# A two-layer adaLN kernel: another order up to the first scan, and the gate products spread over two tiles

**Profile.** One profiled execution on the slowest core, in us unless ns is written; L12 is line 12 of the kernel. 1 busy time (PEld: TensorE's weight loads), 2 busy tenths in 40 slices (PEclk: granted clock), 3 DMA queues, 4 the chain that ended last, 5 costly groups with the idle time before them and its releaser, 6 DMA issues.

```text
span 369.3 us, 5861 instructions; the slowest of 8 cores (364.5 to 369.3 us)
## 1 busy us (share of the span) xinstructions
PE 328.8 (89%) x2229; PEld 259.4 (70%) x2229; DVE 265.0 (72%) x436; ACT 237.7 (64%) x393; POOL 182.7 (49%) x98
## 2 busy tenths in 40 slices
PE   5699698999999899869989989988887979999895
PEld 1644346988787777757979989976755636777784
DVE  0388525987999999786988999954379637433765
ACT  1585538899999999884999899424337452132321
POOL 1151010699999999789999889801000001000032
PEclk9599989999999999998999999999999999899899
DMA  5930000311011111520241210001999000000000
GB/s 116 293 123 3 0 0 4 120 54 57 34 54 59 57 62 47 175 94 0 55 147 59 55 57 30 0 2 39 299 327 363 21 2 1 0 2 0 2 2 14
DMA packets 10971, 26.11 MB, mean 71 GB/s; under 512 B 2592, under 2 KB 3232, under 8 KB 10176
## 3 DMA queue, kind: packets, MB, share of 16 engines
q1 hardware_dynamic: 10656, 25.72, 22.0%
q10 hardware_dynamic: 288, 0.03, 0.1%
HBM read 25.55 MB, written 0.20 MB: 70 GB/s over the span
## 4 chain that ended last, share of the span: by engine, by line
PE 59%; DVE 17%; ACT 14%; issue 5%; DMA 3%; POOL 1%; POOLq 0%; SPq 0%; DVEq 0%
DVE st_ring L1719 8%; PE ps L699 7%; PE ps L723 7%; ACT sw L1270 4%; ACT dA_ring L1259 4%; PE ps L891 4%; PE ps L587 4%; PE ps L738 3%; PE ps L580 3%; PE ps L1066 3%; DMA wcol<-in_wcol_dram 3%; PE ps L626 2%; PE ps L539 2%; PE ps L697 2%; PE ps L1036 2%
## 5 line engine op out<-in xcount | busy, mean ns | idle before, releaser
L1520 POOL TENSOR_TENSOR st_ring<-st_ring,cbc 128x2048 f32<-128x2048 f32 x31 | 141.3, 4561 | 8.8 <-DVE st_ring L1719 6.7
L1270 ACT ACTIVATE sw<-uT,bct 128x512 f32<-128x512 f32 x120 | 85.4, 712 | 11.8 <-PE ps L699 10.0
L1259 ACT ACTIVATE dA_ring<-dt_,aneg 128x512 f32<-128x512 f32 x128 | 90.4, 710 | 0.0
L699 PE MATMUL ps<-ident,sw 128*128 128x128 f32 x480 | 74.2, 278 | 7.0 <-DVE st_ring L1719 4.9
L1719 DVE TENSOR_TENSOR_SCAN st_ring<-dA_ring,carry,ps 128x512 f32<-128x512 f32 x64 | 77.5, 1266 | 3.6 <-ACT dA_ring L1259 2.1
L1719 DVE TENSOR_TENSOR_SCAN st_ring<-dA_ring,ps 128x512 f32<-128x512 f32 x64 | 73.4, 1203 | 3.3 <-ACT dA_ring L1259 1.2
L723 PE MATMUL ps<-ident,st_ring 128*128 128x128 f32 x512 | 74.5, 274 | 0.2 <-POOL st_ring L1520 0.2
L699 PEld LDWEIGHTS ps<-ident,sw 128*128 128x128 f32 x480 | 54.8, 142 | 14.4 <-DVE st_ring L1719 7.0
L723 PEld LDWEIGHTS ps<-ident,st_ring 128*128 128x128 f32 x512 | 60.2, 143 | 5.3 <-issue 4.2
L1566 POOL TENSOR_TENSOR g<-hT,g 128x512 f16<-128x512 f32 (+1 forms) x6 | 6.7, 1118 | 46.4 <-DVE g L2047 46.4
L1557 POOL TENSOR_TENSOR ks<-kk,wkt 128x512 f32<-128x512 f32 x1 | 1.6, 1576 | 54.1 <-ACT wkt L1398 54.1
(11 more groups left out here) (326 smaller groups left out, 496.9 us busy)
## 6 DMA issues: line engine op xcount, KB each, us to landing
cbc<-c_rows SPq DMA_DIRECT2D x32, 256.0 KB, 3.1
w<-in_w_dram SPq DMA_DIRECT2D x3, 1600.0 KB, 23.4
x<-in_x_dram SPq DMA_DIRECT2D x2, 512.0 KB, 9.9
wmix<-in_win_dram SPq DMA_DIRECT2D x2, 512.0 KB, 11.3
wg<-in_wg_dram SPq DMA_DIRECT2D x1, 1024.0 KB, 9.6
wu<-in_wu_dram SPq DMA_DIRECT2D x1, 1024.0 KB, 12.5
wd<-in_wd_dram SPq DMA_DIRECT2D x1, 1024.0 KB, 15.5
dt_<-in_wcol_dram SPq DMA_DIRECT2D x1, 768.0 KB, 6.3
```

The lines of the kernel that those rows point to most:

```text
L699: last = nc.tensor.transpose(dst, sw[:, k % 2, c, j * P:(j + 1) * P], ident[:])
L1259: A(dA_ring[:, i % (2 * EC), :], dt_[:, j, half(th)], ACT.Exp, scale=aneg[:, n, j:j + 1])\
L1270: ins = A(sw[:, k % 2, c, :], uT[:, th * HC + c, :], ACT.Copy, scale=bct[:, th * HC + c, n:n + 1])
L1520: tt(states, states, over(cbc[:, k % RING, :].unsqueeze(1), [P, EC, HT]), ALU.mult).then_inc(s["cmul_done"], 1)
```

**Old kernel.**

- time, median of 3 runs: 371.84 us (370.08 to 373.15)
- profiled execution: 371.09 us, span of its slowest core 369.3 us
- busy in the span: TensorE 328.8, VectorE 265.0, ScalarE 237.7, GpSimd 182.7 us
- GpSimd's products with C (line 1520): 31, 4561 ns each, 141.3 us
- scans (line 1719): 64 of 1203 ns and 64 of 1266 ns
- busy from 148 to 168 us (20.00 us): TensorE 15.83, VectorE 16.82, ScalarE 16.76, GpSimd 16.80 us
- busy from 168 to 190 us (22.00 us): TensorE 21.21, VectorE 18.34, ScalarE 17.68, GpSimd 21.84 us
- busy from 215 to 234 us (19.00 us): TensorE 19.00, VectorE 18.96, ScalarE 18.56, GpSimd 17.30 us

**Task.**

```python
proj = jnp.einsum('blh,eh->ble', hidden_states, in_proj_w)
h, gate = jnp.split(proj, 2, axis=-1)
h = silu(conv1d(h) + conv_b)                      # 4 taps, causal
ssm = jnp.einsum('ble,pe->blp', h, x_proj_w)
dt, Bp, Cp = jnp.split(ssm, [R, R + N], axis=-1)
dt = softplus(jnp.einsum('blr,er->ble', dt, dt_proj_w) + dt_proj_b)
dA = jnp.exp(dt[..., None] * A)
dBu = (dt * h)[..., None] * Bp[:, :, None, :]
s = s * dA_t + dBu_t                              # over the tokens
y = jnp.einsum('lben,bln->ble', states, Cp) + h * D
y = y * silu(gate)
out = jnp.einsum('ble,he->blh', y, out_proj_w)
```

**Patch.** Before the first scan:
- TensorE runs 32 instead of 14 products with zeros before the modulation's columns, and none between these and the transposes.
- ScalarE normalises two of the four late chunks of the first layernorm, GpSimd the other two; the modulation of the first half comes ahead of the exp of A.
- The late half's input projection runs as one block behind the first low-rank product, the B and C products behind the last; ScalarE copies the low-rank result ahead of the last two silus, loads softplus' table after B and C are copied, and copies C of the first half before the second softplus.

In the loop of tiles:
- Six gate chunks instead of four are projected in the first half. A chunk's two products stand in tiles i and i+1, the tanh in i+2, VectorE's product in i+3 (before: i, i+1, i).
- u's late transposes, y's transposes, the output products and the x updates move to other tiles; an output product's four parts stand in two tiles.
- The skip term starts its bank itself, without a clear.

```diff
-EARLY_GATE = 20, 24, 28, 32
-LATE_U = 40, 44, 48, 52
-LATE_GATE = 66, 70, 74, 78
-EARLY_Y = 83, 86, 89, 92
-EARLY_OUT = 95, 96, 103, 104
-X_TILES = 100, 108
-COLUMNS = 110
+GATE_TILES = 20, 25, 30, 50, 55, 60, 66, 71
+LATE_U = 34, 38, 42, 46
+GATES_BEFORE_U = 3
+EARLY_Y = 82, 85, 88, 91
+EARLY_OUT = 94, 96, 100, 102
+X_TILES = 98, 104
+COLUMNS = 106
...
             pe.wait_ge(s["constants_set"], 4)
-            keep_warm(14, 0)
+            keep_warm(32, 0)
...
             last.then_inc(s["mod_mm"], 1)
-            keep_warm(2, 0)
             pe.wait_ge(s["ld_ident"], 16)
             ln_transpose(0, 0, 0)
...
+            pe.wait_ge(s["hc_ready"], 1)
+            low_rank(0, 0, 4)
             for j in range(EC):
+                late_in_proj(j)
+            for j in range(1, EC):
                 pe.wait_ge(s["hc_ready"], j + 1)
                 last = low_rank(0, j, 4)
-                if j == EC - 1:
-                    last.then_inc(s["x_mm"], 1)
-                if j == 1:
-                    bc_by_tokens(0, 0, 5)
-                if j >= 1:
-                    last = bc_by_tokens(0, j, 5)
-                if j == 0:
-                    late_in_proj(0)
-                    late_in_proj(1)
-                if j == 1:
-                    late_in_proj(2)
-                    late_in_proj(3)
+            last.then_inc(s["x_mm"], 1)
+            for j in range(EC):
+                last = bc_by_tokens(0, j, 5)
             last.then_inc(s["bc_mm"], 1)
...
             early_u(0)
             c_transpose(0, 1)
-            early_u(1)
             pe.wait_ge(s["dtr_ready"], 2)
             for j in range(EC):
                 dt_proj(1, j)
+                if j == 1:
+                    early_u(1)
...
-                clear(c)
                 tokens = slice((th * HC + c) * P, (th * HC + c + 1) * P)
                 for j in range(EC):
-                    mm(ps[:, c, j * P:(j + 1) * P], hc[:, j, tokens], skip[:, j, :], start=False, stop=False)
+                    mm(ps[:, c, j * P:(j + 1) * P], hc[:, j, tokens], skip[:, j, :], start=j == 0, stop=False)
...
+                    elif c == GATES_BEFORE_U:
+                        pe.wait_ge(s["uT_sb"], 2 * EC)
+                    else:
+                        pe.wait_ge(s["gate_out"], c)
+                    gate_proj(c, 0, 7)
+                if i - 1 in GATE_TILES:
+                    gate_proj(GATE_TILES.index(i - 1), 1, 7)
...
+            modulate(0, 0, 0, 0, 1, 0, range(1))
             act.wait_ge(s["ld_alog"], 16)
             then(A(alog[:], alog[:], ACT.Exp))
             then(nc.scalar.mul(aneg[:], alog[:], -1.0))
-            modulate(0, 0, 0, 0, 1, 0, range(1))
             nc.scalar.preload_act_table_set("sqrt_and_others")
-            ln_root(0, 1)
             act.wait_ge(s["ld_small"], 16)
             last_tap(0, 0)
+            ln_root(0, 1)
+            act.wait_ge(s["ln_scale"], 2)
+            for c in range(HC, HC + HC // 2):
+                A(xn[:, c, :], x[:, c, :], ACT.Identity, scale=rs[:, c:c + 1], bias=nmr[:, c:c + 1])\
+                    .then_inc(s["ln_late"], 1)
...
             low_rank_out(0, 4)
+            conv_silu(1, 2)
+            conv_silu(1, 3)
             bc_out(0, 5)
+            nc.scalar.preload_act_table_set("softplus")
             for j in range(EC):
                 softplus(0, j)
             low_rank_out(1, 0)
+            c_out(0, 1)
             for j in range(EC):
                 softplus(1, j)
...
-                if i - 1 in EARLY_GATE:
-                    gate_tanh(EARLY_GATE.index(i - 1))
-                if i - 1 in LATE_GATE:
-                    gate_tanh(HC + LATE_GATE.index(i - 1))
+                if i - 2 in GATE_TILES:
+                    gate_tanh(GATE_TILES.index(i - 2))
...
-                if i in EARLY_GATE:
-                    gate_out(EARLY_GATE.index(i))
-                if i in LATE_GATE:
-                    gate_out(HC + LATE_GATE.index(i))
+                if i - 3 in GATE_TILES:
+                    gate_out(GATE_TILES.index(i - 3))
```

More of the change, by code:

```diff
@@ L302, in adaln_two_layers @@
             "pool_step": "Pool",
-            "constants_set": "Pool: 4 ones, zeros, epsilons; 5 conditioning spread over columns; 9 late chunks of the first layernorm",
+            "constants_set": "Pool: 4 ones, zeros, epsilons; 5 conditioning spread over columns; 7 two late chunks of the first layernorm",
             "c_silu": "Act: silu of the conditioning",
@@ L320, in adaln_two_layers @@
             "ln_early": "Act: an early chunk that Act normalised",
+            "ln_late": "Act: a late chunk of the first layernorm",
             "ln_norm": "DVE: a late chunk normalised, second and third layernorm",
@@ L551, in ln_transpose @@
                 if th and n == 0:
-                    pe.wait_ge(s["constants_set"], 5 + HC)
+                    pe.wait_ge(s["constants_set"], 5 + HC // 2)
+                    pe.wait_ge(s["ln_late"], HC // 2)
                 elif th:
@@ L582, in in_proj, with gate_proj @@
                 last.then_inc(s["in_mm"], 1)
[L585 to L588, removed]
+            def gate_proj(c, k, b):
+                last = mm(ps[:, b, :], hT[:, k, c * P:(c + 1) * P], win[:, k, E:], start=k == 0, stop=k == KC - 1)
+                if k == KC - 1:
+                    last.then_inc(s["in_mm"], 1)
             pe.wait_ge(s["ld_win"], 16)
@@ L732, in y_transpose, with out_proj @@
                 last.then_inc(s["u_T"], 1)
-            def out_proj(c, b):
+            def out_proj(c, b, blocks=range(EC)):
                 pe.wait_ge(s["yT_sb"], c + 1)
-                for j in range(EC):
+                for j in blocks:
                     last = mm(ps[:, b, (c % 2) * D:(c % 2 + 1) * D], hc[:, j, c * P:(c + 1) * P], wo0[:, j, :],
                               start=j == 0, stop=j == EC - 1)
-                last.then_inc(s["out_mm"], 1)
+                if blocks[-1] == EC - 1:
+                    last.then_inc(s["out_mm"], 1)
             added = 0
@@ L750, in _ @@
                     skip_term(0, SKIP.index(i))
-                if i in EARLY_GATE:
[L752 to L755, removed]
+                if i in GATE_TILES:
+                    c = GATE_TILES.index(i)
+                    if c == 0:
                         pe.wait_ge(s["ld_wing"], 16)
                         pe.wait_ge(s["gate_raw"], 1)
-                    gate_proj(c, 7)
+                    elif c == GATES_BEFORE_U:
[5 more added lines that the diff above has]
+                    gate_proj(GATE_TILES.index(i - 1), 1, 7)
                 if i == GATES:
@@ L786, in _ @@
                     else:
-                        pe.wait_ge(s["gate_out"], HC)
+                        pe.wait_ge(s["gate_out"], GATES_BEFORE_U)
                     u_transpose(u_late[j], 7)
-                if i in LATE_GATE:
[L790 to L795, removed]
                 if NS * EC + LAG <= i < NS * EC + LAG + HC:
@@ L812, in _ @@
                         pe.wait_ge(s["x_ready"], 1)
-                    out_proj(c, OUT_BANKS[c // 2])
+                    out_proj(c, OUT_BANKS[c // 2], range(0, 2))
+                if i - 1 in EARLY_OUT:
+                    c = EARLY_OUT.index(i - 1)
+                    out_proj(c, OUT_BANKS[c // 2], range(2, EC))
                 first = FIRST_SUM if i < NS * EC + LAG else NS * EC + LAG + HC - 1
@@ L1196, in _ @@
             then(nc.scalar.mul(aneg[:], alog[:], -1.0))
-            modulate(0, 0, 0, 0, 1, 0, range(1))
             nc.scalar.preload_act_table_set("sqrt_and_others")
-            ln_root(0, 1)
             act.wait_ge(s["ld_small"], 16)
             last_tap(0, 0)
+            ln_root(0, 1)
[3 more added lines that the diff above has]
+                    .then_inc(s["ln_late"], 1)
+            last_tap(0, 1)
+            last_tap(0, 2)
             nc.scalar.preload_act_table_set("silu_and_others")
-            last_tap(0, 1)
             conv_silu(0, 0)
-            last_tap(0, 2)
+            modulate(0, 1, 0, 0, 1, 0)
             last_tap(0, 3)
             conv_silu(0, 1)
-            modulate(0, 1, 0, 0, 1, 0)
+            last_tap(1, 0)
             conv_silu(0, 2)
-            last_tap(1, 0)
+            last_tap(1, 1)
             conv_silu(0, 3)
-            last_tap(1, 1)
+            last_tap(1, 2)
             conv_silu(1, 0)
-            last_tap(1, 2)
+            last_tap(1, 3)
             conv_silu(1, 1)
[L1216 to L1219, removed]
             def low_rank_out(th, b):
@@ L1286, in _ @@
                 k, j = i // EC, i % EC
-                if i == 1:
-                    c_out(0, 1)
                 if j == 3 and k + 2 < STEPS:
@@ L1461, in _ @@
             pool.wait_ge(s["ln_scale"], 2)
-            for c in range(HC, TC):
+            for c in range(HC + HC // 2, TC):
                 ts(xn[:, c, :], x[:, c, :], mv[:, c, 0:1], rs[:, c:c + 1], ALU.subtract, ALU.mult)\
@@ L1642, in _ @@
             dve.wait_ge(s["ln_sd"], NH)
```

(4 more changed lines are left out.)

**Predicted.** The path to the first scan and the scan stage, with VectorE's scans and GpSimd's products nearly always busy, were taken to matter. 2 + 7 + 4 = 13 us less, of which 11 taken: 361 us, range 355 to 367.

**Effect.** Change in run time: -2.7%.

| | before | after |
|---|---|---|
| time, median | 371.23 us (4 runs, 370.08 to 373.15) | 361.21 us (4 runs, 361.01 to 361.57) |
| profiled execution: time, span of its slowest core | 371.09, 369.3 us | 361.57, 359.7 us |
| first scan, slowest core (all cores) | 61.99 us (57.4 to 62.0) | 56.15 us (51.3 to 56.2) |
| slowest core, first scan to the end | 307.3 us | 303.5 us |
| the same on all cores | 306.6 to 307.5 us | 302.7 to 304.3 us |

The ratio is 0.9726, 95% interval 0.9681 to 0.9771: 10.0 us less. The span of the slowest core loses 9.6 us: 5.8 before the first scan and 3.8 behind it.

What follows compares the result with a forecast made beforehand.

Steps and rivals of the forecast that it cites:

- the cold start: Kernel start: 18 more warming products give TensorE full clock when weights land; columns and transposes nearly halve, about 2 us.
- up to the first scan: Path to first scan: low-rank and step products run earlier, first scan near 54 us; 8 us less, 7 in the sum.
- the scan stage: To about 238 us: later eviction removes most of VectorE's tanh wait, 3 us; split products and dropped clears, 1 us.
- The step that failed: Before first scan: the second half's low-rank product, low_rank(1), begins at about 43 us instead of 50.85 us.
- GpSimd's slack: Scan stage: GpSimd's products have only some 8 us of slack, so 3 us of VectorE's 7.9 us wait was counted.
- Behind the last scan: What follows the scan stage, about 132 us, was claimed untouched by the change.
- The opposing case: First scan moves only 3 us, silus before softplus; u's late transposes at tile 34 await GpSimd; 372 us, no separate chance.

**Why the prediction was right in size and partly wrong in its reasons.**

The kernel went from 371.2 to 361.2 us; 361 was forecast, in 355 to 367. The forecast summed 2 us at the cold start, 7 us more up to the first scan and 4 us in the scan stage to 13, and took 11 of them. On the slowest core of each profile 5.8 us were gained before the first scan, 2.2 in the scans and 1.6 behind them. So the close hit owes something to luck: the 2 us taken off the sum had no reason given and made up for most of an oversized start, and 1.6 us came from where the forecast had nothing.

**The main cause is the order up to the first scan, and it was oversized.** With the new start alone the kernel took 364.1 us, 7 us less than before, and from the first scan to the end it took the 306 to 307 us it had taken on nearly all cores. The first scan on the slowest core moved from 61.99 to 56.15 us, 5.8 us and not 9. All but 0.2 us of this comes between the first low-rank product of the first half and that of the second half: 23.47 us before, 17.80 after. The mechanism was right: the first half's low-rank result is now used under the second half's convolution, where TensorE had waited 0.87 and 3.15 us. With the longer wait went the clock's fall to 0.50 that came with it on all eight cores, and the step products took 3.68 us for 5.40.

The step that failed is that the second half's low-rank product could begin at about 43 us, even before the 2 us of the cold start; from there to the first scan it is 11.2 us, as forecast. It began at 44.94 us, and the 2 us of the cold start were not there to be taken off (see below). (That step gave 8 us, of which the sum took 7 without a reason.) The forecast followed ScalarE's silus and table loads as if TensorE were free. It is not: 3.65 us of B and C products and the step products stand ahead in its queue, and it was busy for all 20 us from 30 to 50 us. With 24 of the 32 B and C products left out, the stretch from the first half's last three low-rank blocks to the first scan shrank from 20.8 to 18.25 us and the kernel to about 357.6 us.

**The cold start** was forecast at 2 us. On the slowest core the stretch from the modulation's columns to the input projection did shrink by 1.9 us, 7.20 to 5.31, but the input projection then ran partly at half clock, 8.46 us for 7.11, and the first low-rank product came at 27.14 us for 27.38: next to nothing was left. With the old 14 and 2 warming products put back the kernel took only 0.9 us more, 361.97 and 362.28 us, since the core that sets the time was cold in both; in the kernel after its weights came at 12.2 us, 1.1 us after the 32 products had run out. A typical core gained about 2.2 us. The Trainium skill, page "TensorE: Matmul & The Clock Gate", Part 1, says that the throttled state is the default and that activity releases it; this trace agrees, with 0.50 from 10 to 12 us in the idle stretch before, and 1.00 there with the products.

**The scan stage: 4 us were forecast, 2.2 came, and by another way.** The forecast was that VectorE's 7.9 us of waiting for the gates' tanh would go and GpSimd's slack would let 3 us of it through. The wait did go, but a wait of 4.1 us of TensorE for VectorE's eviction took its place. With the spread over tiles undone alone, 6.0 us of the tanh wait came back, and the 128 scans took only 1.0 us more (173.2 for 172.2 us); with four chunks in each half alone they took 172.3. What the forecast did not see is the clock: before, TensorE stood idle 2.05 us at the middle of the stage, its granted clock fell to 0.50 behind it on all eight cores, and such a fall costs the scans about 1.7 us: 91.6 us with one fall against 89.9 without in the second half of the same loop. The new loop cuts that wait to 1.46 us, and the clock stays at 1.00 there on all cores. Of the 2.2 us that the scans gained on the slowest core (174.4 to 172.2), the fall is 1.7 and the rest of the loop's changes 0.5. With the new start, the old loop and 8 filling products in that wait the clock held there on all eight cores, and the scans took 173.8 to 173.9 us on seven of them, about 1.2 us of it, by an estimate, the fill's own overrun, where the same loop without the fill took 174.4 to 176.0 on all cores but one. That kernel took 361.4 and 362.8 us; its first scans happened to come early, at 51.0 to 53.6 us, so its time flatters it a little.

That rest of 0.5 us is a sum of larger terms. In the new loop old-style gates, four in each half, take 174.3 us even without a fall, so the gate changes win 2.1 us there; the old loop without a fall takes 172.7 us (one core), so the other moves must cost about 1.6. Which of them does was not tried.

**Behind the last scan**, forecast as untouched, 1.6 us are gained on the slowest core (132.9 to 131.4 us from the last scan's start). The code is the same there. In the windows of this part the slowest core shows two falls of the clock before, at 310 to 320 and 340 to 350 us, and after the change one at 330 to 340 us and part of one at the very end; core 7 before, which shows only one at the very end, takes 130.5 us. With the spread of the gates undone alone, this part took 132.8 to 133.0 us on four cores of six, so that run's scans alone understate what it lost. All this is read from the traces and not tested, and why the falls shift is open.

**The opposing case** was a first scan only 3 us earlier because ScalarE's silus bind, and a stall at u's late transposes. The first scan came 5.8 us earlier, and ScalarE does not set it. At u's late transposes TensorE did wait, 1.6 us and once, but for VectorE's eviction of a gate chunk and not for GpSimd; GpSimd itself waited less for the scans than before (2.4 us for 6.7).

**What to carry to other kernels.**

Move work under an idle stretch only after summing what already stands in that engine's queue: the engine that was idle may become the one that sets the end of the stretch. Read the granted clock around every wait of TensorE of a microsecond or two, not only at the start; a wait that costs nothing in the schedule can cost products at half clock behind it, and a change may gain by shortening it unasked. A time set by the slowest of eight cores gains only what that core gains: warming that helped a typical core by 2.2 us brought 0.9.

**What the runs showed of the hardware.**

One wait of 2.05 us, with waits of 1.09 and 1.03 us in the 14 us ahead of it, was followed by a granted clock of 0.50 for about 3 us on all cores of the kernel before, and with the same loop behind the new start on seven of eight. With the same wait and two much like those ahead (1.22 and 1.03 us) it fell on three of eight cores with both gate changes undone; behind a last wait of 1.46 us it fell on none. So two cores with the same rows can differ by 1.7 us by the clock alone.

At the start the gap alone does not decide either. In the kernel after, the clock of one core fell where the warming products ended 1.09 us before the weights landed; with both gate changes undone one core had a gap of 1.66 us there and kept 1.00, and with the spread undone one with 0.59 us fell.

Three cores of the kernel after (1, 3 and 6) show one more fall, between 37 and 42 us, where the step products take 5.2 to 5.4 us for 3.7; the products ahead of it are those of B and C with 32 columns each, and TensorE has no wait there. Over the profiles of the kernels with the new order and all 32 of these products, 18 of 48 cores fell there; with 24 of them left out none of eight did. That points to these products, but it is one profile, and it was not tried apart.
